# Keeping the MLP's first-layer sums on chip, and reordering the attention stage, in a GNN stack on one core

### What is the reference?

```python
x = layernorm(x + gnn_lstm(x, adj))                 # x: 128 batches x 128 nodes x 128 features
x = layernorm(x + attention(x))                     # 4 heads, masked softmax over the nodes
agg = einsum('nm,bmd->bnd', A_hat, x).reshape(-1, 128)
h   = relu(batchnorm(agg @ W1.T + b1, g1, be1))     # 256 columns, statistics over all 16384 rows
out = batchnorm(h @ W2.T + b2, g2, be2)
x = layernorm(x + out.reshape(128, 128, 128))
x = layernorm(x + three_products(x, W, adj))
```

### What does the change do?

The attention stage copies the first layer's sums out of PSUM: half 0 into the place where the aggregate used to be kept (`x_all`), half 1 into a new tile `first_all`; the copy of the aggregate itself is dropped. `bn_stats` reads the copies. The second pass has no first layer: ACT reads the kept sums, PE makes the second layer's sums alone, and DVE takes both the statistics and the copy of them. The softmax's maximum and subtraction become separate entries of DVE's list, as do the mask product and the scores on PE and the reciprocal on DVE; the lists' orders and lags, the banks in HOME and the semaphores (one for each half or batch) are new.

```diff
--- before.py
+++ after.py
@@ -237,6 +237,12 @@
         def lane_sems(name):
             return [sem(f"{name}_{s}") for s in range(LANES)]
 
+        def half_sems(name):
+            return [sem(f"{name}_{s}") for s in range(2)]
+
+        def batch_sems(name):
+            return [sem(f"{name}_{s}") for s in range(GB)]
+
...
@@ -247,8 +253,8 @@
         ident_bf = sb("ident_bf", P, BF16)
 
         HOME = {("aggregate", 0): 4, ("attend", 0): 7, ("attend", 1): 7, ("attend", 2): 7, ("attend", 3): 7,
-                ("back", 0): 7, ("first", 0): 5, ("first", 1): 4, ("keys", 0): 5, ("probT", 0): 4, ("probT", 1): 6,
-                ("probT", 2): 7, ("probT", 3): 4, ("queries", 0): 6, ("turn", 0): 6, ("values", 0): 5}
+                ("back", 0): 7, ("first", 0): 7, ("first", 1): 5, ("keys", 0): 5, ("probT", 0): 5, ("probT", 1): 6,
+                ("probT", 2): 7, ("probT", 3): 5, ("queries", 0): 6, ("turn", 0): 6, ("values", 0): 4}
...
 
         f3 = Area(sb("late_scratch", 21 * GC))
+        first_all = sb("first_all", B * P)
...
+        def first_cols(m, g):
+
+            if m == 0:
+                return xcols(g)
+            if isinstance(g, int):
+                return first_all[:, g * GC:(g + 1) * GC]
+            return first_all[:, bass.ds(g * GC, GC)]
...
                     nc.gpsimd.tensor_tensor(lo, raw2[name], f32(hi), ALU.subtract).then_inc(late_lo, 1)
 
-            groups(pool, [("copy", 0, 0), ("rstd", 0, 4), ("padd", 0, 3)], do, pairs=4)
+            groups(pool, [("rstd", 0, 4), ("copy", 0, 0), ("padd", 0, 3)], do, pairs=4)
...
+                    for m in range(2):
+                        wait_if(act, w1_sums[m], g - 1)
                     copy(agg_r[place][0], home("aggregate")).then_inc(agg_hi, 1)
-                    copy(xcols(g), home("aggregate")).then_inc(agg_kept, 1)
-
-            groups(act, [("probT", 3, 3), ("norm", 0, 4), ("queries", 0, 1), ("att", 0, 3), ("exp", 0, 2),
-            ("turned", 0, 0), ("values", 0, 1), ("probT", 0, 2), ("probT", 1, 2), ("exp", 1, 2),
-            ("aggregated", 0, 4), ("probT", 2, 2), ("keys", 0, 0)], do, pairs=4)
+                if what == "first":
+                    act.wait_ge(w1_sums[part], g + 1)
+                    copy(first_cols(part, g), home("first", part)).then_inc(first_kept[part], 1)
+
+            groups(act, [("probT", 3, 3), ("aggregated", 0, 5), ("att", 0, 3), ("norm", 0, 4), ("queries", 0, 1),
+                          ("keys", 0, 1), ("exp", 0, 2), ("turned", 0, 0), ("first", 1, 6), ("exp", 1, 2),
+                          ("first", 0, 5), ("probT", 0, 2), ("values", 0, 1), ("probT", 2, 2), ("probT", 1, 2)], do, pairs=4)
...
+                wait_if(act, w2_sums, g - 1)
                 for m in range(2):
-                    act.wait_ge(w1b_sums, g * 2 + m + 1)
-
-                    wait_if(act, w2_sums, g - 1)
-                    nc.scalar.activation(hid_f[u][m], banks[:, 2 * u + m, :], ACT.Relu, bias=bn_work[:, 14 + m:15 + m],
+                    nc.scalar.activation(hid_f[u][m], first_cols(m, g), ACT.Relu, bias=bn_work[:, 14 + m:15 + m],
...
-            def second_sums(i, u):
-                g = i * 2 + u
-                act.wait_ge(w2_sums, g + 1)
-                copy(xcols(g), banks[:, 4 + u, :]).then_inc(z_kept, 1)
-
-            def hidden_pair(i):
-                hidden(i, 1)
-                second_sums(i, 0)
-                hidden(i + 1, 0)
-                second_sums(i, 1)
-
-            hidden(0, 0)
-            hidden_pair(0)
-            with act.Fori(1, GROUPS // 2 - 1) as i:
-                hidden_pair(i)
-            hidden(GROUPS // 2 - 1, 1)
-            second_sums(GROUPS // 2 - 1, 0)
-            second_sums(GROUPS // 2 - 1, 1)
+            for u in range(2):
+                hidden(0, u)
+            with act.Fori(1, GROUPS // 2) as i:
+                for u in range(2):
+                    hidden(i, u)
...
                 dve.wait_ge(hat_work_done, 6)
                 dve.wait_ge(hat_product, 1)
-                nc.vector.tensor_tensor(raw2["hatT"], nadjT, home("attend")[:, 0:P], ALU.mult).then_inc(hat_turned, 1)
+                nc.vector.tensor_tensor(raw2["hatT"], nadjT, home("aggregate")[:, 0:P], ALU.mult).then_inc(hat_turned, 1)
...
-                if what == "soft":
-                    if isinstance(g, int) and g == 1 and part == 0:
-                        hat_scaled()
-                        hat_made()
-
+                n = GB // 2 * HEADS
+                score = banks[:, 0:HEADS, part * 2 * P:(part + 1) * 2 * P].rearrange("q h (b j) -> q h b j", b=GB // 2)
+                largest = maxes[:, part * n:(part + 1) * n].rearrange("q (h b) -> q h b", h=HEADS)
+                if what == "max":
                     dve.wait_ge(scores, g + 1)
-                    score = banks[:, 0:HEADS, part * 2 * P:(part + 1) * 2 * P].rearrange("q h (b j) -> q h b j", b=GB // 2)
-                    n = GB // 2 * HEADS
-                    largest = maxes[:, part * n:(part + 1) * n].rearrange("q (h b) -> q h b", h=HEADS)
-                    nc.vector.tensor_reduce(out=largest, in_=score, axis=AX.X, op=ALU.max).then_inc(row_max, 1)
-                    dve.wait_ge(row_max, g * 2 + part + 1)
-                    wait_if(dve, prob_turned, (g - 1) * GB + 2 * part + 2)
+                    nc.vector.tensor_reduce(out=largest, in_=score, axis=AX.X, op=ALU.max).then_inc(row_max[part], 1)
+                if what == "sub":
+                    dve.wait_ge(row_max[part], g + 1)
+                    for b in range(2):
+                        wait_if(dve, prob_turned[2 * part + b], g)
                     nc.vector.tensor_tensor(heads_of(prob[part]), score,
                                             largest.unsqueeze(3).broadcast_to([P, HEADS, GB // 2, P]),
-                                            ALU.subtract).then_inc(shifted, 1)
+                                            ALU.subtract).then_inc(shifted[part], 1)
                     if isinstance(g, int) and g == 0 and part == 1:
                         hat_sums()
+                    if isinstance(g, int) and g == 1 and part == 1:
+                        hat_scaled()
                 if what == "sum":
-                    dve.wait_ge(exps, g * 2 + part + 1)
-                    wait_if(dve, y_made, g - 1)
-                    n = GB // 2 * HEADS
+                    dve.wait_ge(exps[part], g + 1)
                     nc.vector.tensor_reduce(out=sums[place][:, part * n:(part + 1) * n].rearrange("q (b h) -> q h b", h=HEADS),
-                                            in_=heads_of(prob[part]), axis=AX.X, op=ALU.add).then_inc(summed, 1)
+                                            in_=heads_of(prob[part]), axis=AX.X, op=ALU.add).then_inc(summed[part], 1)
+                if what == "recip":
+                    for half in range(2):
+                        dve.wait_ge(summed[half], g + 1)
+                    wait_if(dve, y_made, g)
+                    nc.vector.reciprocal(rden, sums[place]).then_inc(inverted, 1)
                 if what == "add":
-                    dve.wait_ge(summed, g * 2 + 2)
-                    nc.vector.reciprocal(rden, sums[place]).then_inc(inverted, 1)
                     dve.wait_ge(inverted, g + 1)
                     dve.wait_ge(att_turned, g + 1)
                     wait_if(dve, x2_kept, g)
@@ -1124,19 +1129,23 @@
                         for lane in range(LANES):
                             dve.wait_ge(x1_kept[lane], units_of(lane))
                     dve.wait_ge(y_sums, g + 1)
+                    wait_if(dve, shift2, g)
                     ln_sums(y_f, 0, GB).then_inc(att_work, 1)
                 if what == "agg_low":
-                    dve.wait_ge(agg_kept, g + 1)
+                    if isinstance(g, int) and g == 0:
+                        hat_made()
+                    dve.wait_ge(agg_hi, g + 1)
                     nc.vector.tensor_tensor(agg_r[place][1], home("aggregate"), f32(agg_r[place][0]), ALU.subtract)\
                       .then_inc(agg_lo, 1)
                 if what == "stats_of":
-                    dve.wait_ge(w1_sums, g * 2 + part + 1)
+                    dve.wait_ge(first_kept[part], g + 1)
                     at = part * GROUPS * 6 + g * 6
                     dst = bn1_stats[:, at:at + 6] if isinstance(at, int) else bn1_stats[:, bass.ds(at, 6)]
-                    nc.vector.bn_stats(dst, home("first", part)).then_inc(bn1_done, 1)
-
-            groups(dve, [("stats", 0, 2), ("sum", 1, 1), ("agg_low", 0, 3), ("soft", 0, 0), ("soft", 1, 0),
-            ("stats_of", 1, 4), ("add", 0, 1), ("sum", 0, 0), ("stats_of", 0, 3)], do, pairs=4)
+                    nc.vector.bn_stats(dst, first_cols(part, g)).then_inc(bn1_done, 1)
...
+            groups(dve, [("max", 1, 1), ("agg_low", 0, 4), ("sub", 0, 1), ("recip", 0, 2), ("sub", 1, 1),
+                          ("add", 0, 2), ("stats_of", 1, 6), ("sum", 0, 1), ("stats", 0, 2), ("sum", 1, 1),
```

(151 more changed lines are left out.)

### Where does the old version spend its time?

How to read it: one execution, slowest core, us unless ns; L and a number is a source line. 1 busy time by engine, 2 the same in 40 slices (tenths; PEclk the granted TensorE clock), 3 DMA queues, 4 the chain that set the end, 5 groups by cost and what they waited for, 6 DMA issues and landing times.

```text
span 1408.5 us, 27143 instructions
## 1 busy us (share of the span) xinstructions
PE 1307.9 (93%) x8884; PEld 1032.6 (73%) x8884; DVE 1055.5 (75%) x2447; ACT 985.8 (70%) x1905; POOL 320.5 (23%) x618
## 2 busy tenths in 40 slices
PE   7999999999999999996689999999995998999997
PEld 6799889889988988985657777777774654555553
DVE  3778677867867776785489999999995455777775
ACT  5876777587677658754378888888883665577776
POOL 0211111111112111111034333334432000233332
PEclk9999999999999999998899999999997999899999
DMA  3001000100100010010000000000001000222221
GB/s 114 1 0 31 16 1 16 31 0 1 31 15 1 16 31 0 1 33 1 1 9 24 24 22 30 22 22 22 22 23 38 0 0 0 62 85 85 89 89 53
DMA packets 19516, 37.59 MB, mean 27 GB/s; under 512 B 3312, under 2 KB 4848, under 8 KB 19312
## 3 DMA queue, kind: packets, MB, share of 16 engines
q1 hardware_dynamic: 19440, 36.60, 7.9%
HBM read 19.81 MB, written 16.78 MB: 26 GB/s over the span
## 4 chain that ended last, share of the span: by engine, by line
PE 77%; DVE 10%; ACT 8%; issue 2%; POOL 2%; DMA 1%; SPq 0%; ACTq 0%; DVEq 0%; POOLq 0%
PE banks L400 12%; PE banks L402 11%; PE banks L401 11%; PE banks L1530 6%; PE banks L1537 6%; ACT early_scratch L820 5%; PE banks L1448 4%; PE banks L1497 4%; PE banks L1341 3%; PE banks L1442 2%; PE banks L1428 2%; PE banks L1460 2%; PE banks L1421 2%; PE banks L1424 2%; PE banks L1472 2%
## 5 line engine op out<-in xcount | busy, mean ns | idle before, releaser
L820 ACT ACTIVATE early_scratch<-banks,consts 128x256 f32<-128x256 f32 (+2 forms) x624 | 310.6, 566 | 113.7 <-PE banks L402 105.9
L400 PE MATMUL banks<-early_rounded 128*128 128x256 f32 (+2 forms) x1040 | 344.7, 331 | 33.8 <-DVE early_rounded L1033 29.9
L401 PE MATMUL banks<-early_rounded 128*128 128x256 f32 (+2 forms) x1040 | 340.5, 327 | 0.0
L402 PE MATMUL banks<-early_rounded 128*128 128x256 f32 (+2 forms) x1040 | 340.0, 327 | 0.0
L400 PEld LDWEIGHTS banks<-early_rounded 128*128 128x128 f32 x1040 | 199.1, 191 | 52.8 <-issue 18.1
L402 PEld LDWEIGHTS banks<-early_rounded 128*128 128x128 f32 x1040 | 198.9, 191 | 13.2
L401 PEld LDWEIGHTS banks<-early_rounded 128*128 128x128 f32 x1040 | 199.0, 191 | 12.7
L676 POOL CAST early_rounded<-early_scratch 128x512 fp32r<-128x512 f32 (+2 forms) x160 | 89.0, 569 | 494.2 <-DVE early_scratch L1028 494.2
L776 ACT ACTIVATE attention_scratch<-banks 128x512 f32<-128x512 f32 x256 | 142.6, 595 | 68.3 <-PE banks L1448 50.3
L827 ACT ACTIVATE early_scratch<-early_scratch 128x512 f32<-128x512 f32 (+2 forms) x176 | 86.6, 518 | 55.4 <-DVE early_scratch L1019 44.7
L1028 DVE TENSOR_TENSOR early_scratch<-early_scratch 128x512 f32<-128x512 f32 (+2 forms) x176 | 92.2, 543 | 43.6 <-ACT early_scratch L827 39.4
(11 more groups left out here) (155 smaller groups left out, 2456.4 us busy)
## 6 DMA issues: line engine op xcount, KB each, us to landing
early_scratch<-in_x_dram SPq DMA_DIRECT2D x16, 512.0 KB, 3.6
x_away<-attention_scratch SPq DMA_DIRECT2D x32, 256.0 KB, 2.0
late_scratch<-x_away SPq DMA_DIRECT2D x32, 256.0 KB, 2.7
out_dram<-late_scratch SPq DMA_DIRECT2D x32, 256.0 KB, 2.0
x_all<-in_WihT_dram SPq DMA_DIRECT2D x1, 1024.0 KB, 8.3
x_all<-in_WhhT_dram SPq DMA_DIRECT2D x1, 768.0 KB, 9.2
wqkv<-in_Wqkv_dram SPq DMA_DIRECT2D x1, 192.0 KB, 8.8
kept_scratch<-in_W_dram SPq DMA_DIRECT2D x1, 192.0 KB, 2.5
```

What stands on the lines that cost most here:

```text
L400: pe.matmul(out, wt[0], mv[0], start=start, stop=False)
L401: pe.matmul(out, wt[1], mv[0], start=False, stop=False)
L402: return pe.matmul(out, wt[0], mv[1], start=False, stop=stop)
L820: nc.scalar.activation(gate_f[lane][gate][:, 0:cols], bank(bank_set("lstm", n, unit), gate)[:, 0:cols], ACT.Tanh if gate == G else ACT.Sig ...
```

### What were the times without the change?

| what | value |
|---|---|
| the profiled execution's own time; its span | 1410.25 us; 1408.5 us |
| busy share of the span: TensorE (PE), VectorE (DVE), ScalarE (ACT), GpSimd (POOL) | 93%, 75%, 70%, 23% |
| chain of work that ended last, by engine | PE 77%, DVE 10%, ACT 8% |
| PSUM-to-SBUF copy 128x512 on ACT | 595 ns |
| BatchNorm and ReLU 128x512 from PSUM, second pass, ACT | 776 ns |
| bn_stats 128x512, DVE, from PSUM; from SBUF | 698 ns; 694 ns |

### Faster or slower?

The edit saved 3.9% of the run time.

The kernel after takes 1355.13 us (median of 4 runs, 1353.06 to 1355.89) against 1408.94 us before (4 runs); the ratio is 0.9614, with a 95% interval of 0.9598 to 0.9631. The profiled execution took 1355.45 us, with a span of 1353.7 us.

A forecast was written before the change was run, and what follows sets the result against it. The prediction took TensorE to bound both the second pass and the attention: 1408.6 us less 43 us in the second pass and 5 us in the attention gives 1360 us, range 1346 to 1374 us.

The forecast's parts named there:

- The term: Second pass: without the first layer, 32 groups fall from 99.5 to about 55 to 57 us, 43 us less.
- two banks to let TensorE run ahead: Second pass: two hidden tiles and two banks let TensorE run ahead by one group, at 1.72 us a group.
- VectorE's work: Second pass: bn_stats and a copy from PSUM take VectorE about 0.70 and 0.65 us, by estimate.
- little slack: Second pass: ScalarE's two ReLUs, 776 ns each, take at most 1.55 us a group, against TensorE's 1.72 us.
- the mis-sized term: Attention: a head falls from 11.17 to 11.0 us with the new order, 5 us less over 32 heads.
- fill and drain: Attention: filling and draining the longer pipeline should cost about what it does now.
- bubbles among the transposes of probabilities: Attention: only bubbles can be gained; four transposes take 0.58 us right behind the scores, 0.44 us amid others.
- ScalarE's extra copy: Attention: ScalarE loses one copy of 595 ns and gets two, about 5% more of a head, which still fits.
- The way to the other side: Attention: engines lose step, a head takes 12.6 us, 45 us more, kernel 1411 us; chance of slower by over 0.2%: 0.02.

### Why was the prediction right, and where its terms were off?

**The main cause is the second pass.** The prediction said that 32 groups without a first layer lose 43 us, TensorE staying the bound. Measured between the two BatchNorm aggregations, the pass fell from 108.8 to 65.1 us, 43.6 of the 54.8 us of the span. It is shown from both sides: the kernel before with only the kept sums and the short pass had a pass of 65.7 us, and the kernel after with the old pass put back had one of 108.6 us and took 1395.5 us.

**The term was right in sum, not in its parts.** The prediction took 1.72 us a group, 55 to 57 us in all, with two banks to let TensorE run ahead. (The 99.5 us that it took for the old pass is 3.11 us a group; between the aggregations it was 108.8 us.) The products took 59.2 us, 1.85 us a group, and the excess has two sources. At the start the granted clock is 0.73, TensorE having stood from 1072.5 to 1078.5 us until the statistics were folded in: the first 13 of 128 products take 7.6 us, where 13 of 0.43 us are 5.6 us. Later, at full clock, a pair of groups takes 3.56 us and not 3.44 us, about 2 us over the pass (an estimate, 0.12 us for each of 16 pairs). The prediction compared VectorE's work, 0.70 and 0.67 us a group as foreseen, with TensorE's 1.72 us; but VectorE holds the bank during both, and TensorE's next weight load for that bank starts 0.14 us after the copy ends (1103.40 to 1103.54 us). ScalarE, on which the prediction saw little slack, is not the limit, though its ReLUs take 799 to 813 ns and not 776 ns: the ReLU that was needed had ended 0.5 us before the copy. That VectorE sets this pace is read from the times and the kernel's waits; no run took it away.

What made up for this was not in the sum. From the first second-layer product to the second aggregation the pass fell by 38.0 us (98.6 to 60.6 us). The other 5.7 us lie ahead of that product, which used to come 10.2 us after the first aggregation, behind the first-layer products of two groups at 0.43 us each (0.23 us later on), and now comes 4.5 us after it. That the two together met the forecast 43 us so closely is in part luck.

**The attention gained 11.3 us, not 5.** This is the mis-sized term. A head was taken at 11.0 us against 11.17 us, and fill and drain as unchanged. The regular head fell from 11.15 to 10.86 us (7.8 us in 27 heads), fill and drain gave 3.7 us, counted from the first scores; what shortened those was not tried. The prediction looked for bubbles among the transposes of probabilities right behind the scores, 0.58 us against 0.44 us; that bubble is still there after (1.46 us for 12 against 1.32 us at the rate of 0.44 us for 4). The bubble that went was at the other eight transposes: TensorE stood for 0.13 us and then took 1.09 us, since they waited until VectorE had read the first layer's statistics out of their PSUM bank. All 16 fell from 2.24 us with that gap to 1.90 us. Taking that wait alone out of the kernel before brought its head to 11.00 us and the kernel to 1404.3 us: half of the head's gain. The other half was lost there to the next product, which the times put down to the values' copy out of its bank.

**The kept sums were not free in the attention.** The prediction said that ScalarE's extra copy fits, and by busy time it does. But with the kept sums and the short second pass alone, on the old lists and banks, the kernel took 1372.5 us: there the copies cost the attention 6.5 us (a head of 11.39 us against 11.15 us), because the transposes then waited for ScalarE's copy instead of VectorE's statistics. The new lists and banks pay that back and 11.5 us on top, counted from the first scores. The split softmax has no measurable part in it: with maximum and subtraction joined again the kernel took 1355.8 us, with the same head of 10.86 us. Which of the other changes to lists, banks and semaphores gives how much beyond the one wait was not tried.

**The way to the other side did not come about.** Three engines falling out of step would have cost 45 us. The prediction put them at 90 to 95% each, while its own rows have 99, 95 and 83%. ScalarE rose to 88% of a head, VectorE stayed at 95%, and TensorE at 99%.

### What carries over to other kernels?

If a pass exists only because statistics over everything must come first, keep what the first pass made: the price is one engine's copies, the gain is the bound engine's whole second computation. Price the copies not by the engine's busy share but by the PSUM bank that they hold: here the same copies cost 6.5 us with one table of banks and orders and went along with a gain of 11.5 us with another. And where the bound engine's idle time is called "issue", or put down to an engine that had long been done, look for the instruction on another engine that ends about 0.14 us before it, in the bank that is written next: here VectorE's statistics in the attention, and VectorE's copy in the second pass, where the view named ScalarE.

### What did the runs show of the hardware that was not expected?

A short wait cost TensorE more than it stood still. With the wait TensorE stood for 0.13 us and the eight transposes then took 1.09 us; without it they took 0.91 us. That is 0.31 us for a gap of 0.13 us, as their first weight load could not start before the bank was free (with the wait it starts at 902.67 us, 0.12 us after the end of the matmuls ahead; without it at 1010.81 us, 0.27 us before their end). The Trainium skill, page "TensorE: Matmul & The Clock Gate", section "Architectural detail: the array is 16× 32×32, not 1× 128×128", says that the engine's queue can pull weight loads ahead of matmuls in flight; the trace agrees for the run without the wait, and with the wait there is no such overlap.

Reading the ReLU's input from SBUF instead of PSUM did not make it faster: 799 to 813 ns against 776 ns for 128x512 on ScalarE. The Trainium skill, page "VectorE: DVE Perf Modes", section "The TRN2 errata — SBUF-src ops pay a fixed extra latency per instruction", gives ScalarE a fixed cost of 224 cycles from SBUF and 172 from PSUM; at the 1.2 GHz of its table that is an estimate of 43 ns more, and the trace agrees in direction with 23 to 37 ns.
